# Moving the residual from batch rows to token tiles by 56 transfers on chip

### What is the reference?

```python
x = x + _L0_xattn_ref(_layernorm(x), ctx, ctx, ...)
x = x + _L0_ffn_ref(_layernorm(x), ...)        # 8 experts, one per token
x = x + _L1_xattn_ref(_layernorm(x), ctx, ...) # 8 heads of 64
x = x + _L1_ffn_ref(_layernorm(x), ...)        # 32 experts, 8 per token, and a shared one

def _L1_ffn_ref(hidden_states, ...):
    flat = hidden_states.reshape(-1, d)
    logits = flat @ gate_w.T
    scores = jax.nn.sigmoid(logits)
    topk_w, topk_i = _group_topk(scores)
    topk_w = topk_w / jnp.clip(topk_w.sum(axis=-1, keepdims=True), 1e-12)
    ...
    out = sum over experts of w * ((silu(flat @ wg.T) * (flat @ wu.T)) @ wd.T)
    return out + shared
```

### Which lines change?

x is no longer stored to DRAM and loaded. Each of the 25 token tiles is cut where a batch ends, which makes 56 pieces; each piece is one transfer from x to acc, SBUF to SBUF. SyncE issues those of the even tiles, ScalarE those of the odd tiles. Five semaphores count the landed pieces, one for every five tiles, and VectorE's statistics wait for one at a time. SyncE's loads of the gate and of the table `lower` are issued behind its pieces, and ScalarE's pieces ahead of its square root.

```diff
--- before.py
+++ after.py
@@ -1859,9 +1859,22 @@
             statistics(NB - 1)
 
 
-def tokens_block(nc, x, acc, x_s, comb, ident, x3_dram, gate_dram, lower_dram):
+def token_pieces(tile):
+
+
+    pieces, t = [], tile * P
+    while t < (tile + 1) * P:
+        b, s = t // S, t % S
+        n = min(S - s, (tile + 1) * P - t)
+        pieces.append((slice(t - tile * P, t - tile * P + n), b, slice(s, s + n)))
+        t += n
+    return pieces
+
+
+def tokens_block(nc, x, acc, x_s, comb, ident, gate_dram, lower_dram):
 
     R = 4
+    SPAN = 5
     LT = 512 // E1
     with ExitStack() as ctx:
         m = Memory(nc, ctx, "tk")
@@ -1886,20 +1899,27 @@
         den_inv = m.sb("den_inv", [P, TT])
         ps_t = [m.ps(f"ps_t{j}") for j in range(R)]
         ps_l = [m.ps(f"ps_l{j}") for j in range(2)]
-        (loaded, x_loaded, stats_done, var_ready, sd_ready, xn_ready, t_done, high_ready,
+        x_loaded = [m.sem(f"x_loaded{j}") for j in range(TT // SPAN)]
+        (loaded, stats_done, var_ready, sd_ready, xn_ready, t_done, high_ready,
          low_ready, l_done, l_ready, score_ready, chain) = (
-            m.sem(n) for n in ("loaded", "x_loaded", "stats_done", "var_ready", "sd_ready",
+            m.sem(n) for n in ("loaded", "stats_done", "var_ready", "sd_ready",
                                "xn_ready", "t_done", "high_ready", "low_ready", "l_done", "l_ready",
                                "score_ready", "chain"))
         block = ctx.enter_context(nc.Block())
 
+        def move(queue, k):
+            for rows, b, of_b in token_pieces(k):
+                queue.dma_start(acc[rows, k, :], x[of_b, b, :]).then_inc(x_loaded[k // SPAN], 16)
+
+        def moved(j):
+            return 16 * sum(len(token_pieces(k)) for k in range(j * SPAN, (j + 1) * SPAN))
+
         @block.sync
         def _(sp):
-            sp.dma_start(x3_dram.rearrange("(b s) d -> s b d", s=S), x[:, :, :]).then_inc(x_loaded, 16)
+            for k in range(0, TT, 2):
+                move(nc.sync, k)
             sp.dma_start(gate[:, :, :], gate_dram).then_inc(loaded, 16)
             sp.dma_start(lower[:, :], lower_dram.partition_broadcast(P)).then_inc(loaded, 16)
-            sp.wait_ge(x_loaded, 16)
-            sp.dma_start(acc[:, :, :], x3_dram.rearrange("(t p) d -> p t d", p=P)).then_inc(x_loaded, 16)
 
         @block.vector
         def _(dve):
@@ -1911,8 +1931,9 @@
                 ins.then_inc(chain, 1)
                 dve.wait_ge(chain, links[0])
 
-            dve.wait_ge(x_loaded, 32)
             for k in range(TT):
+                if k % SPAN == 0:
+                    dve.wait_ge(x_loaded[k // SPAN], moved(k // SPAN))
                 nc.vector.bn_stats(stats[:, k, :], acc[:, k, :]).then_inc(stats_done, 1)
             dve.wait_ge(stats_done, TT)
             variances(nc, dve, TT, stats, mv, sd, stats_done, TT, var_ready)
@@ -1977,6 +1998,8 @@
 
         @block.scalar
         def _(act):
+            for k in range(1, TT, 2):
+                move(nc.scalar, k)
             act.wait_ge(var_ready, 1)
             nc.scalar.activation(sd[:, :], sd[:, :], ACT.Sqrt).then_inc(sd_ready, 1)
 
@@ -2184,7 +2207,6 @@
 def program(nc, a):
     xs_dram = nc.dram_tensor("sorted_in", [SLOTS, D], F32).ap()
     ys_dram = nc.dram_tensor("sorted_out", [SLOTS, D], F32).ap()
-    x3_dram = nc.dram_tensor("x3", [T, D], F32).ap()
     q_dram = nc.dram_tensor("q_parts", [2, D, T], F32).ap()
     with ExitStack() as ctx:
         m = Memory(nc, ctx, "all")
@@ -2213,7 +2235,7 @@
         acc = m.sb("acc", [P, TT, D])
         x_s = [m.sb(f"x_s{i}", [P, DC, T], F32R) for i in range(2)]
         comb = m.sb("comb", [P, E1 + 1, TT])
-        tokens_block(nc, x, acc, x_s, comb, ident, x3_dram, a["gate"], a["lower"])
+        tokens_block(nc, x, acc, x_s, comb, ident, a["gate"], a["lower"])
         experts1_block(nc, acc, x_s, comb, a["we1"], a["out"].rearrange("b s d -> (b s) d"))
 
 
```

### What did one profiled run look like?

The page is one execution under the profiler, slowest core; times in us unless marked ns, Lnnn a source line. Parts: engine busy times, 40 slices in busy tenths (PEclk is TensorE's granted clock), DMA queues, the critical chain, the costliest instruction groups (busy, mean ns, idle before and its releaser), DMA issues. The chain is left out here.

```text
span 2845.9 us, 53551 instructions
## 1 busy us (share of the span) xinstructions
PE 2455.9 (86%) x18413; PEld 2209.9 (78%) x18413; DVE 1670.9 (59%) x3587; ACT 1099.7 (39%) x2245; POOL 1122.3 (39%) x1060
## 2 busy tenths in 40 slices
PE   4399999995288872699999999935999999999999
PEld 2278888874288871499999999935999999999998
DVE  6477777767266655355555555535555555555555
ACT  1155555553266630144444444312333333333333
POOL 2444444534566653223232332202333333333333
PEclk9599999995699985899999999966999999999999
DMA  3355455523355531100000000030000000000001
GB/s 108 109 115 120 109 118 117 119 63 124 120 191 182 178 112 46 45 17 21 16 21 16 16 21 16 6 94 17 18 17 11 17 17 17 11 17 17 12 16 47
DMA packets 105005, 174.11 MB, mean 61 GB/s; under 512 B 21876, under 2 KB 86204, under 8 KB 99260
## 3 DMA queue, kind: packets, MB, share of 16 engines
q1 hardware_dynamic: 85372, 136.70, 16.8%
q0 software_dynamic: 19520, 35.91, 4.5%
HBM read 109.76 MB, written 26.87 MB: 48 GB/s over the span
## 5 line engine op out<-in xcount | busy, mean ns | idle before, releaser
L2083 POOL TENSOR_TENSOR e_hid_s<-e_hid,e_hid_s 128x512 fp32r<-128x512 f32 (+1 forms) x231 | 271.7, 1176 | 536.8 <-ACT e_hid_s L2143 535.9
L2112 DVE TENSOR_TENSOR e_hid<-e_sg,e_ps_u 128x512 f32<-128x512 f32 (+1 forms) x231 | 145.6, 630 | 385.2 <-ACT e_sg L2136 318.5
L61 PE MATMUL e_ps_g<-all_x_s,e_w_s 128*128 128x512 f32 (+1 forms) x1386 | 325.5, 370 | 31.2 <-POOL e_w_s L2075 31.2
L2096 DVE SCALAR_TENSOR_TENSOR all_acc<-e_ps_d,e_wt,all_acc 128x256 f32<-128x256 f32 x825 | 343.0, 475 | 1.2 <-PE e_ps_d L61 1.2
L61 PEld LDWEIGHTS e_ps_d<-e_w_s,e_hid_s 128*128 128x128 f32 x2475 | 325.2, 190 | 12.3 <-POOL e_hid_s L2083 2.0
L61 PE MATMUL e_ps_d<-e_w_s,e_hid_s 128*128 128x256 f32 x2475 | 332.6, 282 | 1.4 <-POOL e_hid_s L2083 1.4
L61 PE MATMUL e_ps_u<-all_x_s,e_w_s 128*128 128x512 f32 (+1 forms) x1386 | 320.0, 366 | 0.0
L436 DVE TENSOR_REDUCE a_neg_max<-a_ps_e 100x1 f32<-100x361 f32 x512 | 248.1, 526 | 70.5 <-PE a_ps_e L619 69.6
L61 PEld LDWEIGHTS e_ps_g<-all_x_s,e_w_s 128*128 128x128 f32 x1386 | 240.9, 190 | 54.7 <-POOL e_w_s L2075 31.3
L61 PEld LDWEIGHTS e_ps_u<-all_x_s,e_w_s 128*128 128x128 f32 x1386 | 253.4, 188 | 31.7
L1121 ACT ACTIVATE a_prob<-a_ps_s,a_neg_max 100x361 f32<-100x361 f32 x256 | 144.7, 565 | 337.7 <-DVE a_neg_max L1006 337.7
(11 more groups left out here) (209 smaller groups left out, 4448.0 us busy)
## 6 DMA issues: line engine op xcount, KB each, us to landing
w_w<-in_w SPq DMA_DIRECT2D x40, 1024.0 KB, 6.8
a_ks<-a_kt_s SPq DMA_DIRECT2D x256, 90.2 KB, 3.0
e_w<-in_we SPq DMA_DIRECT2D x33, 384.0 KB, 3.0
a_ctx<-in_ctx POOLq DMA_DIRECT2D x32, 361.0 KB, 3.6
a_ks<-a_kt_s POOLq DMA_DIRECT2D x128, 90.2 KB, 2.9
a_ctx<-in_ctx SPq DMA_DIRECT2D x32, 361.0 KB, 3.4
a_qs<-q_parts SPq DMA_DIRECT2D x96, 100.0 KB, 4.1
q_parts<-q_q_s SPq DMA_DIRECT2D x16, 400.0 KB, 2.5
```

Of the source, the lines that this page charges most:

```text
L61: ins = nc.tensor.matmul(out, x, y, start=first and n == 0, stop=last and n == len(parts) - 1)
L2083: nc.gpsimd.tensor_tensor(hid_s[q][1][:, 0:cols], hid[q][:, 0:cols], hid_s[q][0][:, 0:cols].bitcast(F32), ALU.subtract).then_inc(hid_low, 1)
L2096: nc.vector.scalar_tensor_tensor(acc[:, t, :], ps_d[k][:, 0:D], wt[p][:, t:t + 1], acc[:, t, :], ALU.mult, ALU.add).then_inc(acc_ready, 1)
L2112: nc.vector.tensor_tensor(hid[q][:, 0:cols], sg[q][:, 0:cols], ps_u[q][:, 0:cols], ALU.mult).then_inc(hid_ready, 1)
```

### What were the times without the change?

| | |
|---|---|
| time, median of 3 runs | 2848.62 us (2842.1 to 2849.4) |
| time of the profiled execution | 2847.57 us |
| its span | 2845.9 us |
| TensorE matmul busy | 2455.9 us (86%) |
| VectorE busy | 1670.9 us (59%) |
| ScalarE, GpSimd busy | 1099.7 us, 1122.3 us (39% each) |
| data moved by DMA | 174.11 MB, mean 61 GB/s |
| clock granted to TensorE, mean | 0.924 of full speed |

### What was expected?

The gap before the experts bounds: about 20 us of issuing and landing plus 1.7 us of last statistics end them near 1890.5 instead of 1910.5, 20 us off the path. Likeliest 2828.5 us, range 2820 to 2838.

### What happened to the run time?

Change in run time: -0.5%.

| | before | after |
|---|---|---|
| time, median | 2848.62 us (5 runs, 2842.1 to 2849.95) | 2833.32 us (5 runs, 2831.28 to 2834.73) |
| ratio, with its 95% interval | | 0.995 (0.9936 to 0.9965) |
| span of the profiled execution | 2845.9 us | 2829.6 us |

What follows compares the result with a forecast made beforehand.

Steps and rivals of the forecast that it cites:

- The path: Between second attention and experts: the whole gap is on the path, VectorE idle 33.4 us with every other engine behind it.
- The two bounds: For sending x once: by bytes 11.9 us at 275 GB/s or 21.6 us at 152 GB/s; by issue about 20 us.
- The step that failed: Issue price of the pieces: 0.60 us each as in nearest on-chip copies, 28 per queue making 16.9 us, plus 3.0 us landing.
- The queues in parallel: Issuing of the moves: about 20 us if both queues, 28 transfers each, work in parallel.
- The overlap and the gate: Statistics overlap transfers except the last five tiles, about 1.7 us; gate and table, issued behind the moves, cost little or nothing.
- The strongest way to the slower side: Transfers of a queue do not overlap: 28 at 3.0 us take 84 us against 33.4, 2899 us; slower had 0.04.
- Its milder form: Both queues share one issuer at 0.60 us per transfer, giving 34 us and no gain.

### Why was the prediction right in kind, and the gain came out a quarter smaller?

The main cause of the measured gain, 2848.62 to 2833.32 us: the stage in which the residual changes its form got 15 us shorter (44.3 to 29.4 us from the last residual block to the first normalised tile). Some 9 us of that come from the transfers: VectorE's wait for them went from 33.42 us to 24.55 us when the 56 pieces replaced the store and the load and the statistics still waited for all of them. Some 6 us come from counting them per five tiles, so that the statistics of twenty tiles run while others are still on their way: with one wait for all, the gap was 35.5 us and the kernel took 2838.47 us, beside 2846.37 us for the kernel before in the same set of runs.

- *The path.* The prediction put the whole gap on the path, because VectorE idled for 33.4 us in it and every other engine stood behind VectorE. That held: the gap shrank by 15.0 us, the time by 15.3 us.
- *The two bounds.* It set a bound by bytes (11.9 us at the load's 275 GB/s, 21.6 us at the store's 152 GB/s) beside a bound by issue (28 issues for each queue), and took some 20 us. The issue is what binds: half the bytes left the 22 us of issuing as it was, and twice as many transfers of the same rows made it 42 us. That the rate after, 111 to 157 GB/s, resembles the store's 152 GB/s is chance: with half the bytes it was 68 GB/s in the same time. And as the two bounds lay within 2 us of each other, the measured time alone could not have told them apart.
- *The step that failed* is the size of one issue. It was carried over from SyncE's copies in the first attention, 0.60 us, the duration of one issue. From one start to the next it came out at 0.79 us: some 0.75 us of issue, and a pause of some 0.04 us that the sum left out. 28 x 0.19 us is 5.3 us, a little more than the 4.8 us by which the time missed the forecast of 2828.5 us. The last issue ended 22.5 us after the residual was ready, its data were there 2.5 us later (3.0 us were summed), and the last statistics took 1.7 us, together 26.7 us where about 22 us were summed.
- *The queues in parallel.* This held. 56 issues from SyncE alone took 41.9 us and the kernel 2850.55 us, so a second queue about halves the stage. In the Trainium skill, DMA: Bandwidth & Descriptors (section "Issuing engines are not separate DMA queues"), issuing from several engines saves only the sequencer's time to initiate a transfer, which it calls usually small relative to the transfer itself. The runs agree on what is saved; but one issue, 0.79 us, was about a third of the 2.5 us until its data were there, and 28 in a row were 22 of the stage's 26.7 us, so it was not small here.
- *The overlap and the gate.* The last five statistics took 1.73 us behind the last transfer, as summed. The gate's load, now issued at 1889.7 us, landed 2.5 us later and the table's 3.1 us after its issue at 1890.5, both ahead of the first transpose at 1897.3 us; they cost nothing.
- *The strongest way to the slower side* was that transfers of a queue do not overlap, at 3.0 us each. They do: each queue sent one every 0.79 us. Its milder form, one issuer for both queues, is refuted by the run from SyncE alone, in which the issues took 0.75 us each and not half of 0.79. The prices of both, 50 us more and no gain, were set against the 33.4 us of waiting alone; with the overlap of the statistics that the forecast itself counted they would have been some 44 us more and a gain of some 3 us.

What stays open is why an issue takes 0.75 us here and 0.60 us there. The other queue accounts for some 0.04 us (0.79 with it, 0.75 without). Single issues lay between 0.54 and 1.37 us with no clear order by bytes. The number of rows may bear on it: with SyncE issuing alone, all pieces with a multiple of 16 rows took 0.54 to 0.60 us and all others 0.63 us or more, and a copy of the first attention has 64 rows (of 361 numbers). But with both queues at work 3 of SyncE's 6 such pieces took 0.76 to 0.79 us, and no run varied the number of rows by itself, so this is not shown.

### What carries over to other kernels?

When one large transfer is replaced by many small ones, count the issues for each queue and price them from one start to the next, by issues of pieces of the same shape where the trace has any; that product, not the bytes, made up most of the stage here, and a median of 0.60 us from copies of another shape made it 5 us too short. Then look for the work that can start on the first pieces: hiding 6.5 us of statistics was worth two thirds as much as the faster transfers. A second idle engine that issues half the pieces decided between a gain of 15 us and a loss of some 4 us.

### What did the runs show of the hardware that was not expected?

- The issue of a transfer from SBUF to SBUF took about the same whether it moved 8 rows of 1 KB (0.65 us) or 100 (0.75 us), and whether the rows had 1 KB or 512 bytes (22.0 us for 28 in both cases), while the two transfers of 3.28 MB before, to DRAM and from it, were issued in 0.33 and 0.38 us. A small transfer can thus be dearer to issue than a large one.
- The transfers hardly queued up behind one another: the last statistics began 2.5 us after the end of the last issue in the changed kernel (1889.87 to 1892.39) and 1.6 us after it with half the bytes (1890.76 to 1892.32), at a DMA share of about 0.5 and 0.26.
